# Mask written by ScalarE, down-weight transposes between products, quantizer zeros unpacked in the setup

## What was changed

Three edits. The mask matmul leaves the loop: ScalarE copies the mask into the two score banks ahead of each head, and the scores accumulate on it. The down-weight transposes of the first feed-forward block are spread over the six half tiles of tiles 8 to 10, two for each, the first between the gate and the up products. The GPTQ zeros are unpacked to bytes, with one added, in the setup, stored to DRAM, and loaded as bytes where the packed words were loaded before.

```diff
 # setup_phase
+            act.dma_start(zin[units, :], gz.rearrange("t u w -> (t u) w")).then_inc(s_zin, 16)
 ...
             dve.tensor_scalar(M.ve[:, :], M.mv[:, :, 1], EPS, None, ALU.add).then_inc(ln_root.asked, 1)
+            dve.wait_ge(s_zin, 16)
+            for e in range(8):
+                dve.tensor_scalar(zint[units, :, e], zin[units, :], 4 * e, 15, ALU.logical_shift_right,
+                                  ALU.bitwise_and).then_inc(s_zunpack, 1)
+            dve.wait_ge(s_zunpack, 8)
+            dve.tensor_scalar(zplus[units, :], zint[units, :, :].rearrange("p w e -> p (w e)"), 1.0, None,
+                              ALU.add).then_inc(s_zunpack, 1)
             ln_root.vector(dve)
 ...
+            sp.dma_start(M.zp.rearrange("t u d -> (t u) d"), zplus[units, :]).then_inc(s_zp, 16)
 # attention0_phase, ScalarE
+            def mask_in(h, g):
+                for j in range(2):
+                    act.wait_ge(s_biased, nth(2 * GH, g, 2 * h + j - 2))
+                    act.activation(M.sc[j][:, :], M.maskneg[:, half(j)], ACT.Copy).then_inc(s_masked, 1)
 ...
                 nf4_signs(2)
+                mask_in(1, g)
 ...
                     evacuate("q", h, 1, g)
+                    if h > 1:
+                        mask_in(h, g)
 ...
                 if not is_last(g):
+                    mask_in(GH, g)
                     evacuate("q", GH, 0, g)
 # attention0_phase, TensorE
+            for j in range(2):
+                pe.matmul(M.sc[j][:, :], M.ident_b[:, :], M.maskneg[:, half(j)], start=True, stop=True)
 ...
                     for j in range(2):
-                        pe.wait_ge(s_biased, nth(2 * GH, g, 2 * h + j - 2))
-                        pe.matmul(M.sc[j][:, :], M.ident_b[:, :], M.maskneg[:, half(j)], start=True, stop=False)
+                        pe.wait_ge(s_masked, nth(2 * GH, g, 2 * h + j))
                         for b in range(QUAD * j, QUAD * (j + 1)):
                             mm = pe.matmul(M.sc[j][:, in_half(b)], qT[:, tile(b)], kT[:, tile(b)], start=False,
-                                           stop=(b % QUAD == QUAD - 1))
+                                           stop=True, skip_group_check=True)
 # ffn0_phase
-DOWN_AT = {(8, 0): (0, 1, 2), (8, 1): (3, 4), (9, 0): (5, 6, 7), (9, 1): (8, 9, 10)}
+DOWN_AT = {pair: tuple(f for f in (2 * n, 2 * n + 1) if f < FT) for n, pair in enumerate((t, j) for t in range(FT - 3, FT) for j in range(2))}
 ...
                 for u in range(2):
+                    if u == 1:
+                        for f in DOWN_AT.get((t, j), ())[:1]:
+                            down_transposes(f)
 ...
-                for f in DOWN_AT.get((t, j), ()):
-                    if f == 0:
-                        pe.wait_ge(first.s_lo, NB)
+                for f in DOWN_AT.get((t, j), ())[1:]:
                     down_transposes(f)
+                if (n == 4 or j == 0) and t + 1 < FT:
+                    weight_transposes(t + 1)
 # ffn1_phase, VectorE
-                z = zeros[:, i, :].rearrange("p (n e) -> p n e", e=8)
-                for e in range(8):
-                    last = dve.tensor_scalar(z[:, :, e], zwords[par][:, u, :], 4 * e, 15, ALU.logical_shift_right,
-                                             ALU.bitwise_and)
-                last.then_inc(s_ints, 1)
 ...
-                dve.scalar_tensor_tensor(ints[:, i, :], nibs[:, i, :], 1.0, zeros[:, i, :], op0=ALU.subtract,
-                                         op1=ALU.subtract).then_inc(s_ints, 1)
+                dve.tensor_tensor(ints[:, i, :], nibs[:, i, :], zeros[par][:, u, :], ALU.subtract).then_inc(s_ints, 1)
```

More of the change, by code:

```diff
@@ L110, in flamingo @@
         M.k1_dram = nc.dram_tensor("k1_dram", [2, KV1, 2, DH1, TOK], F32, kind="Internal").ap()
+        M.zp = nc.dram_tensor("zp", [FT, 3, D], U8, kind="Internal").ap()
         M.nf4_dq = nc.dram_tensor("nf4_dq", [P, NFW], F32, kind="Internal").ap()
@@ L120, in flamingo @@
             M.v_lo = sb("v_lo", [P, KT, GH * DH0], F32R, with_context)
-            phase(setup_phase, x, ctx_in, mask, gains, lnw, wkv1, wqk0, wv0)
+            phase(setup_phase, x, ctx_in, mask, gains, lnw, wkv1, wqk0, wv0, gz)
             flow = stack.enter_context(ExitStack())
@@ L133, in flamingo @@
         M.scale_first = sb("scale_first", [P, 3, D], F16)
-        M.zwords_first = sb("zwords_first", [P, 3, D // 8], I32)
+        M.zeros_first = sb("zeros_first", [P, 3, D], U8)
         M.shift = sb("shift", [P, 1], I32)
-        sb("skip_shift", [P, 56], F32)
+        sb("skip_shift", [P, 120], F32)
         M.s_first_in = [sem(f"s_f1_in0{u}") for u in range(3)]
@@ L205, in nf4_finish, with setup_phase @@
                              ALU.mult)
-def setup_phase(nc, M, sb, sem, x, ctx_in, mask, gains, lnw, wkv1, wqk0, wv0):
+def setup_phase(nc, M, sb, sem, x, ctx_in, mask, gains, lnw, wkv1, wqk0, wv0, gz):
     s_x = [sem(f"s_in_x{b}") for b in range(NB)]
@@ L239, in setup_phase @@
     half = lambda j: slice(j * HALF, (j + 1) * HALF)
+    s_zin, s_zunpack, s_zp = (sem(f"s_gptq_{n}") for n in ("zin", "zunpack", "zp"))
     with ExitStack() as local:
@@ L257, in setup_phase @@
         g_sb = sb("g_sb", [P, 4], F32, local)
+        zin = sb("gptq_zin", [P, D // 8], I32, local)
+        zint = sb("gptq_zint", [P, D // 8, 8], I32, local)
+        zplus = sb("gptq_zplus", [P, D], U8, local)
+        units = slice(0, 3 * FT)
         first = ([(M.v_hi[:, i, :], M.v_lo[:, i, :], c_nat[:, i, :], wv0[0, i]) for i in range(KT)]
@@ L277, in _ @@
                 sp.dma_start(M.k1_rows[part].rearrange("h d t -> (h d) t"), src[:, :].bitcast(F32)).then_inc(s_kout, 16)
+            sp.wait_ge(s_zunpack, 9)
+            sp.dma_start(M.zp.rearrange("t u d -> (t u) d"), zplus[units, :]).then_inc(s_zp, 16)
+            sp.wait_ge(s_zp, 16)
             sp.wait_ge(s_kout, 16 * 2)
@@ L476, in attention0_phase @@
     s_score = sem("s_score")
+    s_masked = sem("s_masked")
     s_biased = sem("s_biased")
@@ L670, in _ @@
             act.sem_inc(s_ev, N_EV - 4)
+            act.sem_inc(s_masked, 2 * GH + 2)
             act.sem_inc(s_nsign, N_NF)
@@ L1027, in _, with load_gptq @@
             over_groups(pe, group)
-def load_gptq(sp, tiles, arrived, gq, gs, gz, t, u):
-    raw, scale, zwords = tiles
+def load_gptq(sp, tiles, arrived, gq, gs, zp, t, u):
+    raw, scale, zeros = tiles
     sp.dma_start(raw[:, u, :], gq[t, u]).then_inc(arrived, 16)
     sp.dma_start(scale[:, u, :], gs[t, u].partition_broadcast(P)).then_inc(arrived, 16)
-    sp.dma_start(zwords[:, u, :], gz[t, u].partition_broadcast(P)).then_inc(arrived, 16)
+    sp.dma_start(zeros[:, u, :], zp[t, u].partition_broadcast(P)).then_inc(arrived, 16)
 def attention1_phase(nc, M, sb, sem, wo1, gq, gs, gz, nibble_shift):
@@ L1111, in _ @@
             for u in range(3):
-                load_gptq(sp, (M.raw_first, M.scale_first, M.zwords_first), M.s_first_in[u], gq, gs, gz, 0, u)
+                load_gptq(sp, (M.raw_first, M.scale_first, M.zeros_first), M.s_first_in[u], gq, gs, M.zp, 0, u)
         @block.gpsimd
@@ L1581, in _ @@
                 silus(n)
+                for f in DOWN_AT.get((t, j), ())[:1]:
+                    down_high(f)
+                for f in DOWN_AT.get((t, j), ())[1:]:
+                    down_high(f)
                 if j == 0 and t + 1 < FT:
@@ L1585, in _ @@
                     signs(N_LATE // len(LATE_PAIRS) - 2)
-                for f in DOWN_AT.get((t, j), ()):
-                    down_high(f)
             for b in range(NB + 4):
@@ L1676, in _ @@
                     levels(2)
-                if j == 0 and t + 1 < FT:
+                for f in DOWN_AT.get((t, j), ())[:1]:
+                    down_low(f)
+                if not DOWN_AT.get((t, j)) and j == 0 and t + 1 < FT:
                     weight_low(t + 1)
@@ L1681, in _ @@
                     levels(N_LATE // len(LATE_PAIRS) - 2)
-                for f in DOWN_AT.get((t, j), ()):
+                for f in DOWN_AT.get((t, j), ())[1:]:
                     down_low(f)
+                if DOWN_AT.get((t, j)) and j == 0 and t + 1 < FT:
+                    weight_low(t + 1)
             def split(b):
@@ L1738, in down_transposes @@
                 if f == 0:
+                    pe.wait_ge(first.s_lo, NB)
                     pe.wait_ge(s_w3, 32)
@@ L1764, in _ @@
                     products(n)
-                    if t + 1 < FT:
-                        weight_transposes(t + 1)
                 else:
                     products(n)
-                for f in DOWN_AT.get((t, j), ()):
-                    if f == 0:
-                        pe.wait_ge(first.s_lo, NB)
+                for f in DOWN_AT.get((t, j), ())[1:]:
                     down_transposes(f)
+                if (n == 4 or j == 0) and t + 1 < FT:
+                    weight_transposes(t + 1)
             for b in range(NB + 1):
@@ L1833, in ffn1_phase @@
         scales = (M.scale_first, sb("scale", [P, 3, D], F16, local))
```

(21 more changed lines are left out.)

## The program it belongs to

```python
score = einsum('bqhd,bkhd->bhqk', h_q, h_k) + position_bias
score = softmax(where(m, score, -inf)); score = where(m, score, 0)
out = einsum('bhqk,bkhd->bqhd', score, h_v) @ w_out.T
...
h = silu(x @ dq1.T) * (x @ dq2.T);  out = h @ dq3.T      # first feed-forward, NF4
...
q = qweight[k // 8] >> (k % 8 * 4) & 15                  # second feed-forward, GPTQ
z = zeros[:, n // 8] >> (n % 8 * 4) & 15
w = q * s[g] - (z + 1) * s[g]
inter = silu(x @ Wg) * (x @ Wu);  out = (inter @ Wd)
```

## The kernel as it stood

| | |
|---|---|
| median of 3 runs | 1587.54 us |
| the profiled execution: its time, its span | 1590.53 us, 1588.5 us |
| setup, 0 to 50 us of the span: PE / DVE / ACT busy | 20.57 / 40.78 / 25.78 us |
| first attention, about 50 to 910 | 833.84 / 684.54 / 515.63 us |
| first feed-forward, about 910 to 1170 | 246.30 / 162.39 / 107.57 us |
| second attention, about 1170 to 1345 | 158.70 / 118.26 / 124.36 us |
| second feed-forward, about 1345 to 1588 | 215.78 / 164.40 / 59.92 us |

### Its profile

How to read it: one execution, slowest core, us unless ns; L and a number is a source line. 1 busy time by engine, 2 the same in 40 slices (tenths; PEclk the granted TensorE clock), 3 DMA queues, 4 the chain that set the end, 5 groups by cost and what they waited for, 6 DMA issues and landing times. The chain is left out here.

```text
span 1588.5 us, 25019 instructions
## 1 busy us (share of the span) xinstructions
PE 1475.2 (93%) x7436; PEld 1222.0 (77%) x7436; DVE 1170.4 (74%) x2090; ACT 833.3 (52%) x1938; POOL 432.2 (27%) x408
## 2 busy tenths in 40 slices
PE   3879999999999999999999998998978999699999
PEld 3668887878888878878888887877866887577677
DVE  7588898888887988988885255874545886878833
ACT  5276476575665664764754433653225896233221
POOL 4323333333243143333332200000024553133300
PEclk9889999999999999999999999999989999799999
DMA  5411210300212112113102003100004441233201
GB/s 169 162 48 47 87 59 20 112 33 32 100 53 66 53 46 86 34 46 106 40 20 73 1 30 134 54 27 1 0 27 104 97 103 49 62 100 98 64 14 40
DMA packets 66051, 99.07 MB, mean 62 GB/s; under 512 B 12848, under 2 KB 33840, under 8 KB 65840
## 3 DMA queue, kind: packets, MB, share of 16 engines
q1 hardware_dynamic: 58256, 83.16, 17.0%
q0 software_dynamic: 2240, 7.34, 1.5%
q10 hardware_dynamic: 5504, 7.93, 1.3%
HBM read 83.53 MB, written 12.78 MB: 61 GB/s over the span
## 5 line engine op out<-in xcount | busy, mean ns | idle before, releaser
L198 DVE SCALAR_TENSOR_TENSOR ncode<-nsign,ncode 128x512 f32<-128x512 bf16 (+1 forms) x462 | 374.9, 811 | 54.9 <-ACT nsign L711 22.7
L711 ACT ACTIVATE nsign<-nnorm 128x512 bf16<-128x512 f32 x420 | 249.3, 626 | 55.5 <-DVE ncode L198 48.0
L649 POOL CAST qk_hi<-raw_qk 128x512 fp32r<-128x512 f32 x62 | 42.2, 680 | 375.1 <-PE pj L912 360.7
L719 ACT ACTIVATE prob<-prob,nmax 128x128 f32<-128x128 f32 x256 | 99.2, 390 | 50.2 <-DVE nmax L827 50.2
L910 PE MATMUL pj<-v_hi,cT_hi 128*128 128x512 f32 x264 | 104.7, 397 | 6.5 <-ACT V L681 6.5
L910 PE MATMUL pj<-cT_hi,qk_hi 128*128 128x512 f32 x256 | 104.8, 409 | 0.3 <-ACT V L681 0.2
L911 PE MATMUL pj<-v_lo,cT_hi 128*128 128x512 f32 x264 | 103.7, 393 | 0.0
L910 PE MATMUL pj<-xT_hi,qk_hi 128*128 128x512 f32 x256 | 101.3, 396 | 1.8 <-POOLq L659 1.8
L912 PE MATMUL pj<-cT_hi,qk_lo 128*128 128x512 f32 x256 | 101.5, 396 | 0.0
L911 PE MATMUL pj<-cT_lo,qk_hi 128*128 128x512 f32 x256 | 100.8, 394 | 0.0
L912 PE MATMUL pj<-v_hi,cT_lo 128*128 128x512 f32 x256 | 100.6, 393 | 0.0
(11 more groups left out here) (248 smaller groups left out, 3826.7 us busy)
## 6 DMA issues: line engine op xcount, KB each, us to landing
raw_qk<-in_wqk SPq DMA_DIRECT2D x31, 512.0 KB, 3.7
raw_o<-in_wo SPq DMA_DIRECT2D x32, 256.0 KB, 2.7
nraw<-in_nf_src POOLq DMA_DIRECT2D x28, 256.0 KB, 4.0
raw_v<-in_wv SPq DMA_DIRECT2D x28, 256.0 KB, 4.2
nf_dq<-nraw ACTq DMA_DIRECT2D x28, 256.0 KB, 2.5
raw<-nf_dq SPq DMA_DIRECT2D x22, 256.0 KB, 2.9
raw_first<-in_gq SPq DMA_DIRECT2D x18, 256.0 KB, 2.6
k1d_hi<-k_dram SPq DMA_DIRECT2D x32, 128.0 KB, 2.7
```

Of the source, the lines that this page charges most:

```text
L198: return dve.scalar_tensor_tensor(code, sign, float(NF4_CODE[k + 1]), code, op0=ALU.min, op1=ALU.max)
L649: pool.tensor_copy(dst, src).then_inc(s_whi, 1)
L711: act.activation(nsign[:, k % 4, :], nnorm[:, c % 2, :], ACT.Sign, bias=-nf4_threshold(lev)).then_inc(s_nsign, 1)
L719: e = act.activation(prob[:, h % 2, tile(b)], prob[:, h % 2, tile(b)], ACT.Exp, bias=nmax[:, h % 2, b:b + 1], accum_out=rsum[:, h % 2, b:b ...
```

## A guess before measuring

The prediction took TensorE's issue order to bound the kernel where the change acts. Its terms summed as 1587.5 - 11 - 6 - 16 + 1.5 = 1556 us, range 1546 to 1567.

## Timing with the edit

The edit saved 1.8% of the run time.

After the change the kernel takes 1559.49 us (median of 4 runs, 1558.23 to 1559.92) against 1587.91 us before, measured beside it: the ratio is 0.9818, 95% interval 0.9806 to 0.9831, or by that ratio 28.9 us less (26.8 to 30.8).

The account below looks back on a forecast made before the run.

Parts of the forecast that it names:

- Zeros: Last feed-forward block: without the unpacking TensorE paces the loop instead of VectorE, 14 us, plus 1.5 us before the first product: -16.
- Setup: Setup: nine more instructions stand in VectorE's serial chain, +1.5 us.
- Down-weight transposes: First feed-forward block: two per half pair with products between hide the 6.1 us of waits for VectorE's residues: -6 us.
- Mask: First attention: 64 mask matmuls leave, worth 14.7 us; ScalarE mostly absorbs 38 us of copies; net -11 us.
- the loss: First attention: VectorE's chain of bias and maximum starts later against the end of the scores, about 0.2 us each.
- The strongest rival: First attention: all 38 us of ScalarE's copies land on the path, total 1590 us; slower was given 0.03.

## Afterwards

### Why the prediction was right, and where its terms were off

The forecast was 1556 us (1546 to 1567), 31.5 us less; the kernel took 1559.49 us, 28.4 us less by the medians. The main cause is the one named largest: VectorE no longer paces the last feed-forward block. With the zeros unpacked in the setup and nothing else the kernel took 1571.94 us, 15.1 us less by the ratio (11.8 to 18.6). The other two edits, each alone, gave 8.3 us (mask, 5.9 to 10.8) and 5.1 us (down-weight transposes, 3.3 to 6.8); the three add up to 28.5 us, as much as all together.

Zeros: right. The forecast set VectorE's 12.3 us for a tile against TensorE's 11 us, and took 14 us from the loop and 1.5 us from the wait before it. A tile then took 10.84 us, the stretch of products fell from 139.8 to 124.8 us, and the wait from 7.9 to 7.2 us, half of what was forecast for it.

Setup: it was put at 1.5 us more, and cost nothing. The nine instructions take 1.35 us in VectorE's row and push its reciprocal from 13.84 to 14.63 us, but in both traces the first key product starts at 26.3 us, and the setup took 57.4 us before and 56.7 after. The step that failed took a place in VectorE's order for a place on the path to the end of the phase.

Down-weight transposes: right in mechanism and near in size. TensorE's 6.1 us of waits for residues became one wait of 1.4 us for the quantizer; 6 us were forecast, 5.1 us measured for this edit alone.

Mask: right that TensorE gains and that ScalarE absorbs the copies; the loss was put too small. The matmuls' 64 x 0.22 us = 14.1 us left the loop. Of this 11 us were to stay; the first attention fell by 6.4 us with the whole change and by 7.6 us with the mask edit alone. The strongest rival, the copies on the path, would have cost 38 us: with the copies left out the kernel took 1558.18 us, the same within the spread. What went was lost on VectorE's side, as the forecast said, and in part in its way: VectorE's chain of bias and maximum starts about 0.2 us later against the scores. That was the whole of the forecast's loss; the runs show more:

- In the two middle heads of a group TensorE waits for probabilities whose chain does not begin with the scores. In a run where VectorE's quantizer levels are cut to an eighth, the bias starts 2.77 us behind the first score product with the mask matmul still there, and 2.99 us without it. The chain keeps its time from the values before, and about half of the 0.44 us saved per head turns into waiting: 14 heads x 0.22 us = 3.1 us. In the last of the 8 groups VectorE has no levels, and there the middle heads lose nothing: from the second head's scores to the third's it takes 15.36 us instead of 15.79. This points to the levels that stand ahead of the bias, however short; no run took them out of the other groups.
- In the fourth head TensorE is held by VectorE's levels. The distance from its scores to those of the next group fell by 0.17 us with full levels and by 0.44 us with short ones, 7 x 0.27 us = 1.9 us. After the change the output products wait for VectorE's sums in 7 groups:

The weight loads of these products, by shape (count, busy us, mean ns, idle before and releaser), after the change:

```profile
L939 PEld LDWEIGHTS pj<-o_hi,a_hi 128*128 128x128 f32 x240 | 45.1, 188 | 11.5 <-DVE acc L881 2.6
```

and with the mask edit on short levels, where that wait is gone:

```profile
L921 PEld LDWEIGHTS pj<-o_hi,a_hi 128*128 128x128 f32 x240 | 45.1, 188 | 9.0
```

With VectorE's levels short the mask edit shortened the first attention by 10.1 us, from 876.1 to 866.0. So of the 14.1 us about 4 are lost even with short levels: the 3.1 us, 0.6 in the first distance of the first group, and 0.4 for two mask matmuls that now stand ahead of the loop. With full levels 2.5 to 3.7 us more are lost, 1.9 of them ahead of the next group. The 7.6 and the 6.4 us differ by about the price of one stretch at half clock (last section): the trace of the whole change has six of them in this phase, that of the mask edit alone five, as the trace before. About half a microsecond stays open.

### What to carry to other kernels

A gain on the busiest engine is worth its issue time only where the next wait does not follow another engine's chain: look up where that chain begins, and whether it passes through the instruction that is taken away. Moving work to an engine with idle time was free here, 34 us of copies for nothing; what counted was whose order the waiting engine stood behind. Where a loop is paced by a second engine by a little (12.3 against 10.8 us), work taken from that engine pays only down to the first engine's pace.

### What the runs showed of the hardware

In some groups of the first attention, and not in others, TensorE falls to half its clock at one place: the probability transposes of the second head, where it waits for VectorE. After the change these transposes wait once for 2.42 us in the second group; in the third and in the fifth they wait twice, for 0.92 and 1.02 us. Timeline of TensorE in the three groups (idle before and releaser in brackets):

```profile
239.34 0.39 PE L941 MATMUL pj<-cT_hi,qk_lo 128*128 128x512 f32 x1
242.15 1.75 PE L987 MATMUL tp<-ident,prob 128*128 128x128 f32 x8 [2.42 <-DVE prob L869]
...
244.56 0.63 PE L941 MATMUL pj<-cT_hi,qk_lo 128*128 128x512 f32 x1
244.98 0.63 PE L939 MATMUL pj<-cT_hi,qk_hi 128*128 128x512 f32 x1
...
351.00 0.66 PE L987 MATMUL tp<-ident,prob 128*128 128x128 f32 x4 [0.92 <-DVE prob L869]
352.68 0.66 PE L987 MATMUL tp<-ident,prob 128*128 128x128 f32 x4 [1.02 <-DVE prob L869]
...
568.01 0.65 PE L987 MATMUL tp<-ident,prob 128*128 128x128 f32 x4 [0.92 <-DVE prob L869]
569.69 0.77 PE L987 MATMUL tp<-ident,prob 128*128 128x128 f32 x4 [1.02 <-DVE prob L869]
```

Busy times by stretch (length, then PE, PEld, DVE, ACT, POOL busy us and counts, the granted clock, DMA share, GB/s), at this place of the second, the third and the fifth group:

```profile
242.20:246.20 4.00, 4.00 (x15) 3.36 (x16) 3.62 (x7) 3.73 (x8) 0.00 (x0) 0.57 0.00 0
...
351.00:355.00 4.00, 2.98 (x16) 2.42 (x17) 3.83 (x5) 3.70 (x8) 1.07 (x1) 1.00 0.00 0
...
569.80:573.80 4.00, 4.00 (x13) 3.27 (x14) 3.62 (x6) 1.88 (x4) 0.00 (x0) 0.57 0.00 0
```

Products start 0.42 us apart in the first of these stretches, against 0.23 us at the full clock: the granted clock is 0.57 on average, with the engine on its lower level, 1.2 GHz, for most of it. The Trainium skill (TensorE: Matmul & The Clock Gate, "What's actually happening") gives the clock two levels, 1.2 and 2.4 GHz; the distances of 0.42 and 0.23 us fit them.

The fall is not the wait. The distance from the second head's scores to the third's, in us, with the groups in brackets:

| trace | waits of the transposes | full clock | half clock behind the wait |
|---|---|---|---|
| whole change | 0.9 and 1.0 us | 17.74 to 17.76 (3, 4, 6) | 19.34 (5) |
| whole change | one of 2.4 us | none | 19.62, 19.65 (2, 7) |
| mask edit alone | 0.9 and 1.0 us | 17.75 (7) | 19.27 (2) |
| mask edit alone | one of 2.4 to 2.5 us | 18.18 to 18.24 (3, 5, 6) | 19.43 (4) |

The longer wait costs 0.4 to 0.5 us, as much as it is longer; the fall costs 1.2 to 1.6 us on top. Falls stand behind either kind of wait, and both kinds also go without one. What decides between them is open. With short levels and the mask edit, where the second head's transposes wait 0.15 us, the clock fell at this place in no group, and every group from the second to the seventh took 105.83 to 105.85 us.

Whether the transposes wait once or twice follows from VectorE. Its timeline after the change, the levels and the bias of the second head in the second and the third group:

```profile
228.30 5.49 DVE L199 SCALAR_TENSOR_TENSOR ncode<-nsign,ncode 128x512 f32<-128x512 bf16 x4
...
236.30 0.68 DVE L853 TENSOR_TENSOR prob<-sc,bias_sb 128x512 f32<-128x512 f32 x1
...
338.06 4.39 DVE L199 SCALAR_TENSOR_TENSOR ncode<-nsign,ncode 128x512 f32<-128x512 bf16 x4
...
344.96 0.68 DVE L853 TENSOR_TENSOR prob<-sc,bias_sb 128x512 f32<-128x512 f32 x1
```

The same four levels take 5.49 us in one group and 4.39 us in the other, and the bias starts 6.7 and 5.0 us behind the scores (229.60 and 339.96 us). The trace shows what runs beside them. Of the 406 levels in this phase, 267 ran while GpSimd was not splitting weights, and none of these took more than 0.70 us; 110 overlapped one of GpSimd's subtractions and took 0.96 us in the median and up to 1.76. In the second group the first of the four levels ran beside a GpSimd copy and took 1.10 us, in the third it ran alone and took 0.68. No run here took GpSimd's work away, so this cause is read from the trace and not shown by an experiment.
